# Causal linear attention in a language-model tower: from chunks of 128 keys to chunks of 64

**Trace summary.** How to read it: one execution, slowest core, us unless ns; L and a number is a source line. 1 busy time by engine, 2 the same in 40 slices (tenths; PEclk the granted TensorE clock), 3 DMA queues, 4 the chain that set the end, 5 groups by cost and what they waited for, 6 DMA issues and landing times.

```text
span 613.4 us, 16676 instructions
## 1 busy us (share of the span) xinstructions
PE 571.4 (93%) x5983; PEld 462.3 (75%) x5983; DVE 490.9 (80%) x1214; ACT 313.9 (51%) x753; POOL 256.4 (42%) x340
## 2 busy tenths in 40 slices
PE   4779899999999999999999999999999999996777
PEld 4557678787878878787878878787877878784566
DVE  3448698897979798897979798897979798776653
ACT  2674745546555555546555655646564654622020
POOL 5746544537171535527072544527073452310000
PEclk9999999999999999999999999999999999997899
DMA  4100101102020200102020100102020100101011
GB/s 143 56 19 20 35 2 29 42 2 71 2 69 0 68 0 22 47 0 68 0 68 0 59 10 17 51 0 68 0 68 0 35 34 0 36 1 35 2 35 35
DMA packets 14511, 19.17 MB, mean 31 GB/s; under 512 B 2338, under 2 KB 12435, under 8 KB 14483
## 3 DMA queue, kind: packets, MB, share of 16 engines
q1 hardware_dynamic: 11410, 10.40, 5.1%
q0 software_dynamic: 3072, 8.39, 4.7%
HBM read 10.39 MB, written 8.39 MB: 31 GB/s over the span
## 4 chain that ended last, share of the span: by engine, by line
PE 80%; DVE 13%; ACT 3%; issue 3%; DMA 1%; DVEq 0%; POOL 0%; ACTq 0%; POOLq 0%
PE score L1023 11%; PE front L977 11%; PE attn L1066 10%; PE score L1127 10%; PE attn L1079 9%; PE front L990 8%; DVE probs L657 7%; PE score L1136 5%; PE attn L1060 5%; PE attn L1037 2%; PE front L962 2%; PE front L1010 1%; PE cps L1113 1%; DVE state L675 1%; PE cps L1101 1%
## 5 line engine op out<-in xcount | busy, mean ns | idle before, releaser
L657 DVE TENSOR_TENSOR probs<-score,causal 128x512 f32<-128x512 f32 x256 | 159.0, 684 | 31.4 <-PE score L1023 29.7
L423 POOL TENSOR_TENSOR vz<-vraw,vscale 128x256 f32<-128x256 f32 x64 | 44.9, 730 | 106.3 <-DVE vscale L784 106.3
L1023 PE MATMUL score<-qeo,kT 32*128 32x256 f32 x1024 | 74.3, 405 | 0.0
L1066 PE MATMUL attn<-probs,vz 128*32 128x128 f32 x2048 | 69.4, 276 | 5.0 <-DVE state L675 4.6
L368 POOL DMA_INDIRECT rows<-table_in,idx x64 | 62.3, 973 | 27.8 <-issue 14.6
L1079 PE MATMUL attn<-wo,attnT 128*128 128x256 f32 x256 | 70.0, 396 | 2.3 <-DVE attnT L668 2.3
L403 POOL TENSOR_SCALAR xn<-rows,rstd,nmr 128x256 f32<-128x256 f32 x30 | 16.3, 550 | 128.0 <-DVE nmr L808 128.0
L1066 PEld LDWEIGHTS attn<-probs,vz 128*32 128x32 f32 x2048 | 52.5, 110 | 16.6 <-issue 16.6
L1079 PEld LDWEIGHTS attn<-wo,attnT 128*128 128x128 f32 x256 | 44.8, 191 | 19.2 <-issue 12.0
L1023 PEld LDWEIGHTS score<-qeo,kT 32*128 32x128 f32 x1024 | 46.8, 186 | 12.3 <-issue 9.7
L393 POOL TENSOR_TENSOR qsq_low<-rq,qsq_high 128x512 fp32r<-128x512 f32 x32 | 40.5, 1286 | 28.2 <-ACT qsq_high L506 28.1
(11 more groups left out here) (114 smaller groups left out, 1315.4 us busy)
## 6 DMA issues: line engine op xcount, KB each, us to landing
result<-h SPq DMA_DIRECT2D x15, 512.0 KB, 2.9
rows<-table_in,idx POOLq DMA_INDIRECT x64, 2.9
result<-h SPq DMA_DIRECT2D x4, 128.0 KB, 1.8
wff_raw<-w_ff_in SPq DMA_DIRECT2D x1, 374.0 KB
vraw<-w_vb_in SPq DMA_DIRECT2D x1, 272.0 KB, 4.2
ksq<-w_q_in SPq DMA_DIRECT2D x1, 256.0 KB, 3.7
ksq<-w_k_in SPq DMA_DIRECT2D x1, 256.0 KB, 3.9
wo<-w_o_in SPq DMA_DIRECT2D x1, 256.0 KB
```

Of the source, the lines that this page charges most:

```text
L423: nc.gpsimd.tensor_tensor(v_heads(vz[a.parity], t, 0, PAIRS), v3, s3, ALU.mult) \
L657: nc.vector.tensor_tensor(probs[t % 2][:, g].rearrange("p m e l -> p (m e) l"), score[:, g].rearrange("p m e l -> p (m e) l"), causal[:].u ...
L1023: mm = nc.tensor.matmul(score[:, g, m].rearrange("p e l -> p (e l)"), kT[b.parity][rows_, m, t * P:t * P + P], qeo[b.parity][rows_, m, t]. ...
L1066: mm = nc.tensor.matmul(oT[GP * g:GP * g + GP, m, :], vz[b.parity][:, t, 4 * m + g, DH * odd:DH * odd + 2 * DH], probs[t % 2][:, g, m, odd ...
```

**Timings so far.**

- median of 3 runs: 619.43 us (617.15 to 628.3)
- profiled execution: 615.71 us, span 613.4 us
- TensorE (PE) busy: 571.4 us, 93%
- VectorE (DVE) busy: 490.9 us, 80%
- ScalarE (ACT) busy: 313.9 us, 51%
- GpSimd (POOL) busy: 256.4 us, 42%
- chain of waits, share of the span: PE 80%, DVE 13%, ACT 3%, issue 3%, DMA 1%

**Computes.**

```python
h = take(table, tokens) + bias
x = layernorm(h)
q, k, v = (x @ Wq), (x @ Wk), (x @ Wv)          # 16 heads of 16
beta = sigmoid(x @ Wb + bb)
q, k = l2norm(q), l2norm(k)                     # per head
scores = einsum('bhlt', q, k) * beta[l] * causal
h = h + einsum(scores, v) @ Wo
y = layernorm(h)
gate = top-2 of softmax(y @ router_W.T + router_b), renormalised over 6 experts
h = h + base_W y + base_b + shared_B shared_A y + sum_e gate_e routed_B[e] routed_A[e] y
```

**Modification.** Chunks have 64 tokens: 8 of them, worked on in 2 rounds of 4. The keys, not the queries, are split into even and odd heads, so that a score product has 128 output rows (two heads by 64 keys) and 64 columns. A round's scores fill the whole score tile and are masked in 4 instructions of 512 elements. v is scaled into vs, and four DMAs copy it into v2, where even and odd heads lie on the halves of the partitions. There are 7 key-value products' sets and states (of which 6 are running sums), held in two banks. Scaling, residual and statistics go by rounds. The heads of round 1 stand among the v tiles, its two projections ahead of the turns of x, and the k product ahead of the turn of the gated activations. The loop is written out. ScalarE's order changes a little: rstd_1 and norm_1 come ahead of take_v, and copy_q(n, 1) and rstd_2 ahead of take_aw. The waits on semaphores that count chunks now count rounds.

```diff
-VZ = 48
+CH = P // 2
+CHUNKS = L // CH
+ROUNDS = T // 2
...
-    for s in range(-2, 2):
-        step(0, s)
-
-    with engine.Fori(0, (SEQS - 4) // 2) as j:
-        step(j, 2, True)
-        step(j, 3, True)
-    for s in range(SEQS - 2, SEQS + 1):
+    for s in range(-2, SEQS + 1):
         step(0, s)
...
-        qeo = [sb(f"qeo{i}", [P, KH, T, 2, P]) for i in range(2)]
+        keo = [sb(f"keo{i}", [P, KH, CHUNKS, 2, CH]) for i in range(2)]
...
-        vz = [sb(f"vz{i}", [P, T, PAIRS, VZ]) for i in range(2)]
-
-        probs = [sb(f"probs{i}", [P, GROUPS, KH, 2, P]) for i in range(2)]
-        state = sb("state", [P, T - 1, KH, HALF])
-        attnT = [sb(f"attnT{i}", [P, KH, P]) for i in range(2)]
+        vs = [sb(f"vs{i}", [P, T, 2, DH, PAIRS]) for i in range(2)]
+        v2 = [sb(f"v2_{i}", [P, CHUNKS, 2, DH, PAIRS]) for i in range(2)]
+
+        probs = [sb(f"probs{i}", [P, GROUPS, 4, KH, CH]) for i in range(2)]
...
-
-        ffn = score[:].rearrange("p t k e l -> p t (k e l)")
+        oT = attn[:].rearrange("p (k l) -> p k l", k=KH)
+        tok = attn[:].rearrange("p (t d) -> p t d", t=2)
+        kv = [attn[:].rearrange("p (c k g) -> p c k g", k=KH, g=HALF),
+              cps[:, 0:3 * KH * HALF].rearrange("p (c k g) -> p c k g", k=KH, g=HALF)]
+
+        ffn = score[:].rearrange("p t c k l -> p t (c k l)")
...
+                def move_v(a):
+
+                    sp.wait_ge(vz_ready, a.at(T, T))
+                    for half in range(2):
+                        for slot in range(2):
+                            sp.dma_start(v2[a.parity][CH * slot:CH * slot + CH, half:CHUNKS:2, slot],
+                                         vs[a.parity][CH * half:CH * half + CH, :, slot]).then_inc(v_moved, 16)
+
                 def run(n, a, b, c):
+                    if a:
...
                     for e in range(2):
                         last = nc.gpsimd.tensor_scalar(
-                            qeo[a.parity][:, m, :, e, :], qT[a.parity][:, m, :].rearrange("p (t l) -> p t l", t=T),
+                            keo[a.parity][:, m, :, e, :],
+                            kT[a.parity][:, m, :].rearrange("p (c l) -> p c l", c=CHUNKS),
                             halves[:, e:e + 1], 1.0, ALU.mult, ALU.mult)
-                    last.then_inc(q_halved, 1)
...
+                        nc.gpsimd.tensor_tensor(vs[a.parity][:, t].rearrange("p two d g -> p g two d"), v3, s3,
+                                                ALU.mult) \
                             .then_inc(vz_ready, 1)
...
                     if a:
-                        square_low(a, 0)
-                        square_low(a, 1)
+                        if is_first(a):
+                            pool.wait_ge(norm_loaded, 16 * 2)
+                            square_low(a, 0)
+                            square_low(a, 1)
+                        halve_k(a, 0)
                     if n and not is_first(n) and not is_second(n):
                         add_bias(n)
                     if a:
-                        if is_first(a):
-                            pool.wait_ge(norm_loaded, 16 * 2)
-                        halve_q(a, 0)
-                        halve_q(a, 1)
+                        if not is_first(a):
+                            square_low(a, 0)
+                            square_low(a, 1)
+                        halve_k(a, 1)
...
                     for g in range(GROUPS):
-                        dve.wait_ge(scored, b.at(T * GROUPS, GROUPS * t + g + 1))
+                        dve.wait_ge(scored, b.at(ROUNDS * GROUPS, rnd * GROUPS + g + 1))
                         nc.vector.tensor_tensor(
-                            probs[t % 2][:, g].rearrange("p m e l -> p (m e) l"),
-                            score[:, g].rearrange("p m e l -> p (m e) l"),
-                            causal[:].unsqueeze(1).broadcast_to([P, KH * 2, P]), ALU.mult).then_inc(masked, 1)
-
-                def attn_out(b, t):
-
...
                     dve.wait_ge(kv_ready, b.at(1, 1))
-                    nc.vector.tensor_tensor(
-                        state[:].rearrange("p t k g -> p (t k) g"), kv,
-                        quadmask[:].unsqueeze(1).broadcast_to([P, (T - 1) * KH, HALF]), ALU.mult).then_inc(kv_out, 1)
-                    dve.wait_ge(kv_out, b.at(1, 1))
-                    for t in range(1, T - 1):
-                        nc.vector.tensor_tensor(state[:, t], state[:, t], state[:, t - 1], ALU.add) \
+                    for half, count in ((0, 4), (1, 3)):
+                        nc.vector.tensor_tensor(
+                            state[:, half:half + 2 * count:2], kv[half],
+                            quadmask[:].unsqueeze(1).unsqueeze(1).broadcast_to([P, count, KH, HALF]),
+                            ALU.mult).then_inc(kv_out, 1)
+
+                def state_sum(b, first, last):
+
+                    for i in range(first, last):
+                        if i == 1:
+                            dve.wait_ge(kv_out, b.at(2, 2))
...
                         stats_1(n)
                     if b:
+                        state_out(b)
+                        state_sum(b, 1, 3)
                         mask(b, 0)
-                        state_out(b)
+                        state_sum(b, 3, CHUNKS - 1)
                     if c:
                         y_low(c, 0)
                     if b:
                         attn_out(b, 0)
-                        mask(b, 1)
-                        residual1(b, 0)
+                    if n and not (a and is_first(a)):
+                        stats_1(n)
                     if a:
                         clamp_q(a, 0)
                         clamp_q(a, 1)
-                    if b:
-                        attn_out(b, 1)
-                    if c:
-                        y_low(c, 1)
-                    if b:
-                        mask(b, 2)
-                        residual1(b, 1)
-                    if n and not (a and is_first(a)):
-                        stats_1(n)
-                    if b:
-                        attn_out(b, 2)
                     if n:
                         shift(n, mv1, rstd1, rstd1_ready, nmr1, nmr1_ready)
                     if b:
-                        mask(b, 3)
-                        residual1(b, 2)
+                        mask(b, 1)
+                    if c:
+                        y_low(c, 1)
+                    if b:
+                        residual1(b, 0)
+                    if b:
+                        attn_out(b, 1)
                     if a:
                         knorm_v(a)
                         beta_logits(a)
+                    if b:
+                        residual1(b, 1)
+                        var_2(b)
                     if n:
                         x_low(n, 0)
-                        x_low(n, 1)
                     if a:
                         beta_of(a)
                         v_factor(a)
+                    if n:
+                        x_low(n, 1)
                     if c:
                         gate_a(c)
-                    if b:
-                        attn_out(b, 3)
-                    if c:
                         gate_rank(c)
                         gate_b(c)
                         gate_c(c)
                     if b:
-                        residual1(b, 3)
-                        var_2(b)
                         shift(b, mv2, rstd2, rstd2_ready, nmr2, nmr2_ready)
...
-                                                  qeo[b.parity][rows_, m, t].rearrange("p e l -> p (e l)"),
-                                                  start=True, stop=True)
-                            if m == KH - 1:
-                                mm.then_inc(scored, 1)
+                    wait_for(pe, masked, b.at(T * 2, 4 * rnd))
+                    for c4 in range(4):
+                        ch = 4 * rnd + c4
+                        for m in range(KH):
+                            for g in range(GROUPS):
+                                rows_ = slice(GP * g, GP * g + GP)
+                                mm = nc.tensor.matmul(score[:, g, c4, m],
+                                                      keo[b.parity][rows_, m, ch].rearrange("p e l -> p (e l)"),
+                                                      qT[b.parity][rows_, m, ch * CH:ch * CH + CH],
+                                                      start=True, stop=True)
+                                if c4 == 3 and m == KH - 1:
+                                    mm.then_inc(scored, 1)
...
                 def b_kv(b):
-                    wait_for(pe, h2_ready, b.at(T, 0))
-                    pe.wait_ge(vz_ready, b.at(T, T - 1))
-                    for t in range(T - 1):
...
-                                mm = nc.tensor.matmul(
-                                    kv[HALF * g:HALF * g + HALF, t * KH + m, :],
-                                    ktok[:, t, m * P + HALF * g:m * P + HALF * g + HALF],
```

(151 more changed lines are left out.)

68 lines of the change are left out of this document (29 added, 39 removed).

**Forecast.** TensorE in program order was taken as the bound, busy 34.23 of 34.75 us a step. 34.75 - 0.8 + 2.6 - 0.5 = 36.0; +19 us over 15 to 16 steps, less some 4 in the ends: 633 us, range 602 to 656.

**Outcome.** Run time went up by 7.7%.

The kernel after the change takes 667.59 us (median of 4 runs, 666.18 to 667.93) against 619.6 us; the ratio is 1.077, 95% interval 1.071 to 1.082. The profiled execution spans 665.7 us against 613.4. It is slower, and the time lies above the forecast range.

What follows compares the result with a forecast made beforehand.

Steps and rivals of the forecast that it cites:

- The side: Whole kernel: slower, at a chance of 0.49, against 0.27 for faster by over 2% and 0.24 for within 2%.
- Halved columns don't halve the time: Scores, heads, state and key-value products on TensorE: columns halve, instructions don't; 10.5 us a step against 11.3.
- TensorE's work: TensorE's steady step: 0.8 us less in short products, 0.5 us less in fewer switches and syncs.
- The waits: New waits in TensorE's order: gates 0.8 us, copy before the last products 0.8, masks about 1; 2.6 a step.
- The ends: Start and end of the kernel, where VectorE leads: some 4 us less.

**Why the prediction was wrong.**

The side was right, the size wasn't: the forecast was 633 us in a range of 602 to 656, and 667.6 was measured.

**The main cause.** The change takes next to nothing from TensorE and puts four new waits into its order. In steady steps TensorE is busy for 34.13 us against 34.24, and idle for 3.55 us against 0.52. The step is 2.92 us longer, and the 15 steps from the first key-value products to the last take 562.7 us instead of 519.1: 44 of the 52 us between the two profiled executions. TensorE was already busy for 98.5% of a step, so each thing that VectorE or ScalarE now finishes too late shows in full. One share was isolated: with the projections of round 1 back between the q products and the k product back behind the turn (the transposes of the gated activations), the kernel took 646.2 us, 21 less. The rest of the steady loss (36.22 against 34.76 us a step) is read from the trace of that run: the heads of round 1 wait 1.1 us for the first residual, the norms 0.5 us for the copies of the turned keys (ktok), and the turn still 0.3 for the gates. No run took these away.

**Halved columns don't halve the time: right, with wrong parts.** The forecast priced four kinds of short products at 10.5 us against 11.3. In the trace they take 10.3 against 11.1, so the gain of 0.8 us came true. Its parts did not: scores 3.88 (3.6 forecast), heads 2.38 (3.5), state 0.91 + 1.15 = 2.06 (1.8) and key-value 2.0 (1.6). That the sum fits is luck. The heads, with 32 columns of weights, pass at 64 in 1.19 us, 18.6 ns each; the scores, with 128 columns of weights, at 64 in 1.94 us, 30 ns each. The Trainium skill (TensorE: Matmul & The Clock Gate, Wait — 56ns, not 53.3ns?) puts the start-to-start time of matmuls at no less than about 25 ns however few the columns. The trace differs for the heads. Why the scores got dearer than the heads is argued, not shown: each of their twice as many products loads 128 columns of keys for 64 columns of queries, and their weight loads rose from 46.8 to 62.7 us. The Trainium skill (TensorE: Matmul & The Clock Gate, LDWEIGHTS) says that it is the number of columns, not of rows, that sets the time of a weight load. The trace agrees as to the rows: loads of 128 columns take 186 ns with 32 rows and 193 with 128. The columns alone don't settle it here: the heads' loads, of 32 columns in both kernels, went from 110 to 153 ns.

**The step that failed: TensorE's work.** The forecast had it fall by 0.8 us in short products and 0.5 us in fewer switches and syncs; it fell by 0.1. It put the price of a new wait at its idle time alone, and at nothing for the products beside it. The kernel before, with only the k product moved ahead of the turn, shows the price: one new wait of 0.68 us made the step 0.95 us longer, as the last products, behind the wait, took 1.99 us instead of 1.73. After the change they take 1.99 as well, and the turn, which now waits for the gates, 0.68 against 0.44; with projections and k product put back, the last products no longer wait and take 1.73 again. At 0.25 us for each of four new waits, an estimate from these runs, about 1 us a step comes back, and what fewer switches saved doesn't show beside it.

**The waits: right in kind, one missed.** 2.6 us were forecast from the gates (0.8; measured 0.62), from the copy awT that the last products read (0.8; 0.69), and from the masks (1.0; the heads of round 1 wait 1.12, though not for the mask alone but for the residual behind it). Missed was the wait of the norms (0.53): with both early projections moved behind them, nothing stands between the transposes of k and the norms, and ScalarE's copies of ktok show. The wait for kT, there before with 0.25, grew to 0.34. Idle time rose by 3.03 us instead of 2.6. Together with the work that didn't fall (1.2 us), this makes the forecast 36.05 us a step into 37.68: over 15 steps, some 18 us from the work and 6 from the waits.

**The ends: wrong.** They were to gain 4 us because VectorE leads there; they lost 9. The first key-value product starts at 46.1 us instead of 40.6, and from the first key-value product of the last sequence to the end it takes 56.9 us instead of 53.8.

The start shows two things, the clock and VectorE's new order. TensorE comes to its q products at 35.8 us instead of 33.9, behind a stretch at half clock. Then the order: the second x_low now stands behind beta_of and v_factor, which wait for ScalarE (ez, 2.96 us), and the q products wait 3.35 us for it. First VectorE and TensorE in the kernel after, then VectorE in the kernel before:

```profile
38.60 0.20 DVE L788 TENSOR_SCALAR ez<-ez 128x64 f32<-128x64 f32 x1 [2.96 <-ACT ez L586]
...
39.56 0.68 DVE L801 TENSOR_TENSOR xT_low<-front,xT_high 128x512 fp32r<-128x512 f32 x1
```

```profile
40.30 1.22 PE L983 MATMUL front<-xT_low,wq_high 128*128 128x512 f32 x2 [3.35 <-DVE xT_low L801]
```

```profile
33.03 1.40 DVE L790 TENSOR_TENSOR xT_low<-front,xT_high 128x512 fp32r<-128x512 f32 x2 [0.33 <-ACT xT_high L532]
```

Before, TensorE's longest wait here was 2.00 us, for the copy of qT; so this costs 1.35 us, and the products right behind it, at half clock, another 2.2. All five kernels with chunks of 64, which share this order, start their first key-value product at 44.4 to 47.2 us; all three with chunks of 128, also the one with its loop written out, at 40.6 to 41.1. No run put the x_low back. In the start the clock fell to half twice after the change, and not before it.

First the kernel after, then the kernel before, in the same stretch of the start (us, busy us and instructions of PE, PEld, DVE, ACT, POOL, then the granted clock, DMA share and GB/s):

```profile
31.80:38.60 6.80, 4.29 (x26) 3.10 (x25) 1.11 (x3) 5.48 (x14) 0.54 (x1) 1.00 0.01 2
38.60:45.40 6.80, 5.11 (x12) 4.04 (x13) 3.35 (x6) 3.37 (x8) 4.57 (x6) 0.50 0.11 23
```

```profile
31.80:38.60 6.80, 4.26 (x21) 2.92 (x19) 3.42 (x8) 6.39 (x16) 0.79 (x1) 1.00 0.00 0
38.60:45.40 6.80, 5.72 (x56) 4.02 (x56) 3.67 (x6) 3.47 (x8) 5.37 (x8) 1.00 0.10 29
```

TensorE had been busy for 4.3 of 6.8 us in both before; in one it then ran at 1.2 GHz, in the other at 2.4. The chunks of 64 aren't at work there yet. What tips the clock was not isolated. In the end of the kernel too the mean clock was lower, 0.88 against 0.96. Writing out the loop belongs to the change as well: alone, in the kernel before, it cost about 4 us (621.4 against 617.6), and its end took 56.1 us at 0.89. With heads, projections and k product put back the end took 47.7 us, at full clock. These are single executions: over a whole execution the kernel before was granted a mean clock of 0.978 to 0.997, the kernel after 0.972 to 0.977.

**What stays open.** The steps after the change are uneven, from 37.2 to 39.2 us, where those before differ by hundredths; written out, the loop of the kernel before stays even, so that isn't it. The longest holds a stretch at half clock, and in several of the others the first heads wait 0.3 to 0.4 us for their mask, which is not the whole difference. A run that took away the additions of the state for good wasn't made: two of them stand ahead of that first mask.

**What to carry to other kernels.**

Where the bounding engine is busy for over 98% of a step, price a restructuring by what stands between each product and its answer, not by the work that other engines lose: VectorE lost 38 us of work and the time rose by 48, and one product on the wrong side of a turn cost 11 us. Add to each new wait something, here some 0.25 us, for the products beside it. Move nothing that another engine needs behind an instruction that waits, and look at the start as well as at the steady step. Before halving the columns of a product, look at the weights that it loads each time: here it paid with 32 columns of weights (4.1 to 2.4 us) and hardly with 128 (4.35 to 3.9). Fewer and larger rounds halve the number of syncs, but also the places where the next block can hide the last one's answer.

**What the runs showed of the hardware.**

- Additions of 2 elements on VectorE, both operands in SBUF, took 470 ns on average (153 at the least), hardly less than 578 ns for 128. In the windows where they run, GpSimd is busy with its own tensor operations (add_bias and square_low from 306.82 to 312.26 us in the step shown); that the two hold each other up is argued, not shown.
- Heads products (128 rows by 32 columns of weights, four side by side, 64 columns streamed) pass at 18.6 ns each, score products (32 by 128, four side by side, 64 streamed) at 30, key-value products (64 by 64, 64 streamed) at 36 (56 in 2.0 us).
- A wait of TensorE makes the products behind it longer: eight products of 256 columns took 1.99 us behind a wait of 0.7 us and 1.73 without one, in the chunks of 128 and of 64 alike.
- With the heads of round 1 moved away from the v tiles, the granted clock of 11 steps fell to a mean of 0.91 although TensorE was busy for 90% of the time; in the change itself it was 1.00 at 91% (at half clock the same products are busy for longer, so the two shares aren't like for like). In the step shown, it fell after 8.5 us in which TensorE had been busy for 6.73, with an idle time of 1.5 us before the first heads.
